# One scan instruction over both state halves of a step, in a Mamba and attention kernel whose order is planned ahead

## The chip, the cores and the metric

The kernel runs on 1 core of one Trainium2 chip. The metric is the device time of one launch in microseconds (us), as the median of several runs. Engines are named as in the profile: PE is TensorE (PEld its weight loads), DVE is VectorE, ACT is ScalarE, POOL is GpSimd and SP is SyncE, which here only issues DMAs.

## The reference, cut to what matters

The input x is 32 samples of 128 channels x 64 x 22. Each sample goes through a bidirectional Mamba block along its 22-long sequences (this is the part that the change touches), then a pairwise attention and a mixture of experts. The state recurrence is

```python
def step(h, inp):
    dt_l, B_l, C_l, u_l = inp
    dA = jnp.exp(dt_l[:, :, None] * A)
    h = dA * h + (dt_l * u_l)[:, :, None] * B_l[:, None, :]
    y = jnp.einsum('bds,bs->bd', h, C_l)
    return (h, y)
```

It runs for 256 inner channels and 16 states per channel, in two directions, over 64 sequences of length 22 per sample, with h = 0 at the start of each sequence.

## The kernel before

A sample's 64 sequences are cut into 3 chunks of 22, 21 and 21 sequences, so a chunk has w = 484 or 462 columns. A chunk in one direction is a unit (6 to a sample). A unit has 16 steps (`NG`); a step K handles 16 inner channels x 8 states on the 128 partitions, and the 16 states of a channel are two halves, j = 0 and 1 (`NSH` = 2). There are 32 x 6 x 16 = 3072 steps in a launch.

A step K is this chain of instructions:

- two DMAs into RR (line 742): dt and dt*u of the step's channels, copied to 8 partitions each, in a ring of 4;
- ACT, twice (line 893, `exp`, j = 0 and 1): dA = exp(A*dt) into the PSUM bank 2*(K%2)+j, w columns in each. It waits until step K-2 has been contracted (`hc_done`), since two steps share a pair of banks in turn. The first column of each sequence was set to 1e25 in dt, so dA is 0 there and the recurrence starts anew without a break in the instruction;
- POOL, once (line 836, `dbu`): DBU = (dt*u)*B for both halves in one instruction of 2w columns. It waits for both scans of step K-2;
- DVE, twice (line 1222, `scan`): the recurrence along w columns, in place in PSUM, for each half. The scan of half j waits for DBU of K and for the exp of half j (`da_ready`);
- DVE, once (line 1232, `con`): HC = h*C over both halves, 2w columns, from PSUM into a ring of 5 in SBUF;
- PE, every 4th step (lines 1031 and 1037, `add`): sums HC over the states into PSUM bank 4.

Around this chain run, for the next unit, the convolution and projections (PE lines 1049 to 1072, ACT lines 910 to 940, POOL 850 and 857, DVE 1253 and 1265), and for the former or current sample the output projection and norms (DVE 1205 to 1211, 1294), the attention (ACT 951 `th`: 512-wide tanh, by far the most numerous ACT instruction; PE 1085 and 1099; DVE 1276 to 1278) and the experts (PE 1177, POOL 844, DVE 1320 to 1346). Banks 5, 6 and 7 are shared by these.

Each engine executes its own instructions in a fixed order. That order is made when the program is built: `plan` declares for each job an engine, a duration in us, a due time in units of steps, and what it follows; `arrange` plays these through with one job at a time on each engine, always taking the ready job with the smallest due time, and writes down the order and the PSUM bank of each job. So an edit to one job's duration or to what it follows re-lays the order on all engines. The program's main body handles 4 samples (384 steps); it is built twice, once for the first 4 samples and once as the body of a loop that runs 7 times.

Of the kernel before, what the change touches and what calls it, by code (L numbers as in the profile page):

```python
# [9 lines left out]
ALU = mybir.AluOpType  # L10
ACT = mybir.ActivationFunctionType
AX = mybir.AxisListType

P = 128
# [10 lines left out]
def hybrid_kernel(nc, x, in_wT, conv_wT, conv_b, xproj_w, xprojT, dt_wT, dt_b, Alog, Dp, out_w, fuseT,  # L25
# [8 lines left out]
    CW = SEQ[0] * V  # L34
    SS = 8
    NSH = STATE // SS
# [5 lines left out]
    NHC = 5  # L42
# [15 lines left out]
    with ctx:  # L58
        def sb(name, shape, dt=F32):
            return ctx.enter_context(nc.sbuf_tensor(name, shape, dt))  # L60
# [44 lines left out]
        RR = sb("RR", [P, 2, 2, 2, CW])  # L105
        DT = sb("DT", [P, H2, CW])
        SP = sb("SP", [P, H2, CW])
        TH = sb("TH", [P, CW])
        DBU = sb("DBU", [P, 2, NSH, CW])
        CR = sb("CR", [P, 2, NSH, CW])  # L110
        HC = sb("HC", [P, NHC, NSH, CW])
        T12 = sb("T12", [P, TOK])
# [38 lines left out]

        ps = ctx.enter_context(nc.psum_tensor("ps", [P, 8, BANK], F32))

        DA_BANK, Y_BANK = 0, 4
        NEVER = 1e25
        SHARED = [5, 6, 7]

# [30 lines left out]
        def unit(u):  # L188
            c, d = divmod(u % UNITS, DIRS)
            return c, d, SEQ[c] * V  # L190

        def place(g):
            h, r = divmod(g, HALF)
# [208 lines left out]
        def body(n, S, prev, first=False):  # L402
# [88 lines left out]
            def plan():  # L491
                jobs = {}

                def add(key, engine, us, due, *follows, frees=None):
                    jobs[key] = (engine, us, due, [f for f in follows if f is not None], frees)

                if cur:
                    for K in range(STEPS):
                        u, g = divmod(K, NG)
                        fresh = K >= RINGK  # L500
                        for j in range(NSH):
                            add(("exp", K, j), "act", 0.58, K - 0.98 + 0.3 * j, K >= 2 and ("con", K - 2) or None,
                                fresh and ("load", K, 0) or None, ("exp", K, 0) if j else K and ("exp", K - 1, 1) or None)
                        add(("dbu", K), "pool", 2.15, K - 0.5, K >= 2 and ("scan", K - 2, 1) or None, K and ("dbu", K - 1) or None,
                            fresh and ("load", K, 1) or None, u and g == 0 and ("bl", u) or None)
                        for j in range(NSH):
                            add(("scan", K, j), "dve", 1.07, K + 0.3 * j, ("exp", K, j), ("dbu", K),
                                ("scan", K, 0) if j else K and ("scan", K - 1, 1) or None)
                        add(("con", K), "dve", 1.07, K + 0.8, ("scan", K, 1), u and g == 0 and ("cl", u) or None, K and ("con", K - 1) or None,
                            K >= NHC and ("add", (K - NHC) // QUAD) or None)  # L510
                    for u in range(S * UNITS):
                        for r in range(NG // QUAD):
                            b = NG // QUAD * u + r
                            half = r % (HALF // QUAD) == 0
                            add(("add", b), "pe", 1.8 + 0.95 * half, QUAD * b + 3.8, ("con", QUAD * b + QUAD - 1),
                                half and b and ("gate", (b - 1) // (HALF // QUAD)) or None, b and ("add", b - 1) or None)
                        for h in range(H2):
                            i = H2 * u + h
                            add(("gate", i), "dve", 0.57, HALF * (i + 1) + 1.21, ("add", HALF // QUAD * (i + 1) - 1),
                                u and ("z3", u, h) or None)  # L520
# [91 lines left out]
                for p in range(NP):  # L612
                    b, kt = passes[p]
                    a, e, lo = edges(p)
# [74 lines left out]
            with nc.Block() as block:  # L689
# [88 lines left out]
                def _(pool):  # L778
# [8 lines left out]
                    for key in order["pool"]:  # L787
# [38 lines left out]
                        if what == "dbu":  # L826
                            K = key[1]
                            u, g = divmod(K, NG)
                            c, d, w = unit(u)
                            if g == 0 and u >= 1:  # L830
                                pool.wait_ge(ld_b[u % 2], 16 * NSH * ((u + 1) // 2))
                            if K >= RINGK:
                                pool.wait_ge(ld_du[K % RINGK], 16 * (K // RINGK))
                            if K >= 2:
                                pool.wait_ge(scan_done, NSH * (K - 1))
                            pool.tensor_tensor(DBU[:, K % 2, :, 0:w],  # L836
                                               RR[:, K // 2 % 2, 1, g % 2, 0:w].unsqueeze(1).broadcast_to([P, NSH, w]),
                                               BR[:, u % 2, :, 0:w], ALU.mult).then_inc(dbu_done, 1)
                        if what == "gx":
# [41 lines left out]
                def _(act):  # L881
                    for key in order["act"]:
                        what = key[0]
                        if what == "exp":
                            _, K, j = key
                            u, g = divmod(K, NG)
                            c, d, w = unit(u)
                            hb, t, par = place(g)
                            if K >= RINGK and j == 0:
                                act.wait_ge(ld_dt[K % RINGK], 16 * (K // RINGK))  # L890
                            if K >= 2:
                                act.wait_ge(hc_done, K - 1)
                            act.activation(ps[:, DA_BANK + K % 2 * NSH + j, 0:w], RR[:, K // 2 % 2, 0, g % 2, 0:w], ACT.Exp,  # L893
                                           scale=aneg[:, d, HALF * hb + 2 * t + par, j:j + 1]).then_inc(da_ready, 1)
                        if what in ("x2", "z2"):
                            _, u, h = key
# [292 lines left out]
                def _(dve):  # L1189
# [23 lines left out]
                    for key in order["dve"]:  # L1213
                        what = key[0]
                        if what == "scan":
                            _, K, j = key
                            c, d, w = unit(K // NG)
                            if j == 0:
                                dve.wait_ge(dbu_done, K + 1)
                            dve.wait_ge(da_ready, NSH * K + j + 1)  # L1220
                            a = ps[:, DA_BANK + K % 2 * NSH + j, 0:w]
                            dve.tensor_tensor_scan(a, a, DBU[:, K % 2, j, 0:w], 0.0, ALU.mult, ALU.add).then_inc(scan_done, 1)  # L1222
                        if what == "con":
                            K = key[1]
                            u, g = divmod(K, NG)
                            c, d, w = unit(u)
                            dve.wait_ge(scan_done, NSH * (K + 1))
                            if g == 0 and u >= 1:
                                dve.wait_ge(ld_c[u % 2], 16 * NSH * ((u + 1) // 2))
                            if K >= NHC:  # L1230
                                dve.wait_ge(y_sum, (K - NHC) // QUAD + 1)
                            dve.tensor_tensor(HC[:, K % NHC, :, 0:w], ps[:, DA_BANK + K % 2 * NSH:DA_BANK + K % 2 * NSH + NSH, 0:w], CR[:, u % 2, :, 0:w],  # L1232
                                              ALU.mult).then_inc(hc_done, 1)
                        if what == "gate":
                            u, h = divmod(key[1], H2)
# [199 lines left out]
```

## Time and profile before

| | |
|---|---|
| median of 3 runs | 13712.06 us (13710.61 to 13730.85) |
| the profiled execution's own time | 13734.97 us |
| its span, first to last instruction | 13733.2 us |
| DVE busy | 11840.1 us, 86% |
| ACT busy | 11438.7 us, 83% |
| PE busy | 10715.1 us, 78% |
| POOL busy | 9731.9 us, 71% |

The profile is of one execution. An engine's busy time is the time in which at least one of its instructions was executing; the idle time of a group is the time in which its engine did nothing just before an instruction of that group, and it is put down to the instruction whose end released it.

### The profile page before, as it was taken

The numbers are of one execution on the slowest core, as the hardware profiler recorded it, in microseconds if no ns is written. First come the engines' busy times: TensorE is split into PE (matmuls) and PEld (weight loads), VectorE is DVE, ScalarE is ACT, GpSimd is POOL, SyncE is SP. The second block draws the span as 40 slices with busy tenths as digits, with TensorE's granted clock in tenths as the row PEclk, the third lists the DMA queues.
The fourth block names the chain that finished last, engine by engine and source line by source line (L and its number), as shares of the span: only waits on it lengthen the run. The fifth ranks groups of instructions, "written<-read, shape, count | busy, mean of one in ns | idle before, by whom it ended". The sixth has DMA issues, their size and how long they took to land. (4 is left out here: it accounts for less than half of the span.)

```text
span 13733.2 us, 195878 instructions
## 1 busy us (share of the span) xinstructions
PE 10715.1 (78%) x60204; PEld 4759.1 (35%) x60204; DVE 11840.1 (86%) x15542; ACT 11438.7 (83%) x21393; POOL 9731.9 (71%) x6199
## 2 busy tenths in 40 slices
PE   4777777787777777878777887788777887778776
PEld 1333333333333333333333333333333333333333
DVE  7898888888889888898888988889888888898883
ACT  4888888888888888888888888888888888888886
POOL 5777777776777777777677777677777777777773
PEclk7888888888888888888888888888888888888887
DMA  4555555555555545555455555555555555555552
GB/s 137 158 159 163 160 157 157 164 154 156 157 156 165 158 154 157 155 163 161 150 160 157 158 162 153 156 157 160 160 156 156 159 162 151 160 155 160 160 155 73
DMA packets 1470403, 2133.17 MB, mean 155 GB/s; under 512 B 85555, under 2 KB 1447916, under 8 KB 1469294
## 3 DMA queue, kind: packets, MB, share of 16 engines
q1 hardware_dynamic: 1469294, 2120.00, 51.3%
q8 instruction: 499, 8.18, 0.3%
q14 instruction: 610, 5.00, 0.1%
HBM read 1898.05 MB, written 221.65 MB: 154 GB/s over the span
## 5 line engine op out<-in xcount | busy, mean ns | idle before, releaser
L836 POOL TENSOR_TENSOR DBU<-RR,BR 128x924 f32<-128x924 f32 (+1 forms) x3072 | 6700.5, 2187 | 2987.8 <-DVE ps L1222 2219.4
L1222 DVE TENSOR_TENSOR_SCAN ps<-ps,DBU 128x484 f32<-128x484 f32 (+1 forms) x6144 | 6709.9, 1128 | 920.2 <-ACT ps L893 501.3
L951 ACT ACTIVATE THS<-GR,FC 128x512 f32<-128x512 f32 (+6 forms) x10752 | 5764.4, 598 | 214.9 <-PE ps L1085 198.1
L893 ACT ACTIVATE ps<-RR,aneg 128x484 f32<-128x484 f32 (+1 forms) x6144 | 3804.7, 642 | 925.0 <-DVE HC L1232 782.9
L1085 PE MATMUL ps<-THS,w2b 128*32 128x512 f32 (+8 forms) x21504 | 2624.2, 561 | 1249.2 <-ACT THS L951 1098.8
L1232 DVE TENSOR_TENSOR HC<-ps,CR 128x924 f32<-128x924 f32 (+1 forms) x3072 | 3479.3, 1134 | 102.7 <-PE ps L1037 17.9
L1037 PE MATMUL ps<-HC,sel 128*32 128x484 f32 (+1 forms) x12288 | 1708.5, 678 | 377.3 <-DVE HC L1232 376.9
L1085 PEld LDWEIGHTS ps<-THS,w2b 128*32 128x32 f32 x21504 | 561.4, 116 | 2596.4 <-ACT THS L951 1669.3
L1049 PE MATMUL ps<-XP,w_conv 128*128 128x462 f32 (+1 forms) x3088 | 1405.2, 599 | 60.7 <-PEq L1377 30.6
L844 POOL TENSOR_TENSOR PR<-PR,X3T 128x1024 f32<-128x1024 f32 x352 | 832.5, 2365 | 196.3 <-DMA PR<-hand_g 194.4
L1037 PEld LDWEIGHTS ps<-HC,sel 128*32 128x32 f32 x12288 | 421.8, 125 | 1547.7 <-issue 951.4
L1049 PEld LDWEIGHTS ps<-XP,w_conv 128*128 128x128 f32 x3088 | 582.8, 198 | 865.1 <-issue 722.5
L1177 PE MATMUL ps<-PR,ew 128*128 128x128 f32 x5632 | 821.1, 309 | 0.0
L1177 PEld LDWEIGHTS ps<-PR,ew 128*128 128x128 f32 x5632 | 796.7, 226 | 0.0
L1099 PE MATMUL ps<-XH,EX 128*128 128x129 f32 x4224 | 653.7, 313 | 28.7 <-DVE XC L1253 14.6
L1099 PEld LDWEIGHTS ps<-XH,EX 128*128 128x128 f32 x4224 | 588.2, 220 | 168.8 <-issue 84.5
L910 ACT ACTIVATE TH<-ps 128x462 f32<-128x462 f32 (+1 forms) x772 | 421.0, 545 | 269.7 <-PE ps L1056 122.4
L1031 PE MATMUL ps<-XC,diag 128*128 128x462 f32 (+1 forms) x768 | 548.5, 806 | 4.0 <-DVE G L1244 4.0
L959 ACT ACTIVATE EX<-ps,b2c 128x512 f32<-128x512 f32 (+3 forms) x672 | 392.6, 584 | 160.5 <-PE ps L1085 159.8
L1064 PE MATMUL ps<-XC,w_cp 128*40 128x462 f32 (+1 forms) x772 | 428.6, 687 | 122.7 <-DVE XC L1253 99.2
L1056 PE MATMUL ps<-XP,w_z 128*128 128x462 f32 (+1 forms) x772 | 450.3, 684 | 94.5 <-DVE T L1294 34.7
L850 POOL TENSOR_TENSOR DT<-DT,SP 128x462 f32<-128x462 f32 (+1 forms) x386 | 447.9, 1182 | 42.2 <-ACT SP L940 40.4
(130 smaller groups left out, 10319.3 us busy)
## 6 DMA issues: line engine op xcount, KB each, us to landing
RR<-hand SPq DMA_DIRECT2D x4096, 231.0 KB
RR<-hand SPq DMA_DIRECT2D x2056, 242.0 KB
PR<-hand_g SPq DMA_DIRECT2D x352, 512.0 KB, 6.6
BR<-hand_bc SPq DMA_DIRECT2D x256, 231.0 KB
CR<-hand_bc SPq DMA_DIRECT2D x256, 231.0 KB
hand<-DT SPq DMA_DIRECT2D x128, 462.0 KB, 5.1
hand<-SP SPq DMA_DIRECT2D x128, 462.0 KB, 5.9
BR<-hand_bc SPq DMA_DIRECT2D x130, 242.0 KB
```

What stands on the lines that cost most here:

```text
L836: pool.tensor_tensor(DBU[:, K % 2, :, 0:w], RR[:, K // 2 % 2, 1, g % 2, 0:w].unsqueeze(1).broadcast_to([P, NSH, w]), BR[:, u % 2, :, 0:w], ...
L844: pool.tensor_tensor(PR[:, :, :], PR[:, :, :], X3T[:, k * P:(k + 1) * P].unsqueeze(1).broadcast_to([P, EXPERTS, P]), ALU.mult).then_inc(gx ...
L893: act.activation(ps[:, DA_BANK + K % 2 * NSH + j, 0:w], RR[:, K // 2 % 2, 0, g % 2, 0:w], ACT.Exp, scale=aneg[:, d, HALF * hb + 2 * t + pa ...
L951: act.activation(THS[:, t % RING, 0:width(p, q)], GR[:, start_of(p, q):edges(p)[1]], ACT.Tanh, bias=FC[:, 16 * kt + 4 * q + r:16 * kt + 4 ...
L1031: pe.matmul(ps[:, Y_BANK, 0:w], diag[:, d, h, :], XC[:, u % 2, h, 0:w], start=True, stop=False, skip_group_check=True)
L1037: last = pe.matmul(ps[32 * t:32 * t + 32, Y_BANK, 0:w], sel[:, par, :], HC[:, (QUAD * b + i) % NHC, j, 0:w], start=False, stop=(QUAD * r + ...
L1049: pe.matmul(o, w_conv[:, d, t, h * P:(h + 1) * P], taken(d, c, t), start=(t == 0), stop=False)
L1085: pe.matmul(ps[32 * q:32 * q + 32, S, at:at + L], w2b[:, r, :], THS[:, (t + q) % RING, 0:L], start=(r == 0), stop=(r == 3), skip_group_che ...
L1099: last = pe.matmul(ps[:, A, 0:P + 1], EX[:, at:at + P], XH[:, kt, :], start=(kt == 0), stop=(kt == it))
L1177: pe.matmul(o, ew[:, e, :], PR[:, e, :], start=False, stop=False)
L1222: dve.tensor_tensor_scan(a, a, DBU[:, K % 2, j, 0:w], 0.0, ALU.mult, ALU.add).then_inc(scan_done, 1)
L1232: dve.tensor_tensor(HC[:, K % NHC, :, 0:w], ps[:, DA_BANK + K % 2 * NSH:DA_BANK + K % 2 * NSH + NSH, 0:w], CR[:, u % 2, :, 0:w], ALU.mult) ...
```

## The change

The two halves of a step are laid side by side: half 0 in columns 0 to w-1 and half 1 in columns w to 2w-1 of the pair of banks, seen as one row of 1024 columns (`DA`). With w = 462 the second half begins 50 columns ahead of the bank's end. DBU is laid out the same way. One scan instruction then goes over 2w columns; it waits for both exps and for DBU. The column at the start of the second half is the first of a sequence, where dA is 0, so nothing is carried from one half to the other. The two exps stay two instructions. In the plan, the two scan jobs of 1.07 us (due K and K+0.3) become one job of 2.0 us (due K) that follows the second exp.

```diff
-        DBU = sb("DBU", [P, 2, NSH, CW])
+        DBU = sb("DBU", [P, 2, NSH * CW])
...
-        DA_BANK, Y_BANK = 0, 4
+        Y_BANK = 4
+        DA = ps[:, 0:2 * NSH, :].rearrange("p (a j) n -> p a (j n)", j=NSH)
...
+        def halves(v):
+            return v.rearrange("p (j n) -> p j n", j=NSH)
...
-                        add(("dbu", K), "pool", 2.15, K - 0.5, K >= 2 and ("scan", K - 2, 1) or None, K and ("dbu", K - 1) or None,
+                        add(("dbu", K), "pool", 2.15, K - 0.5, K >= 2 and ("scan", K - 2) or None, K and ("dbu", K - 1) or None,
...
-                        for j in range(NSH):
-                            add(("scan", K, j), "dve", 1.07, K + 0.3 * j, ("exp", K, j), ("dbu", K),
-                                ("scan", K, 0) if j else K and ("scan", K - 1, 1) or None)
-                        add(("con", K), "dve", 1.07, K + 0.8, ("scan", K, 1), u and g == 0 and ("cl", u) or None, K and ("con", K - 1) or None,
+                        add(("scan", K), "dve", 2.0, K, ("exp", K, 1), ("dbu", K), K and ("scan", K - 1) or None)
+                        add(("con", K), "dve", 1.07, K + 0.8, ("scan", K), u and g == 0 and ("cl", u) or None, K and ("con", K - 1) or None,
...
-                                pool.wait_ge(scan_done, NSH * (K - 1))
-                            pool.tensor_tensor(DBU[:, K % 2, :, 0:w],
+                                pool.wait_ge(scan_done, K - 1)
+                            pool.tensor_tensor(halves(DBU[:, K % 2, 0:NSH * w]),
...
-                            act.activation(ps[:, DA_BANK + K % 2 * NSH + j, 0:w], RR[:, K // 2 % 2, 0, g % 2, 0:w], ACT.Exp,
+                            act.activation(DA[:, K % 2, w * j:w * (j + 1)], RR[:, K // 2 % 2, 0, g % 2, 0:w], ACT.Exp,
...
-                            _, K, j = key
+                            K = key[1]
                             c, d, w = unit(K // NG)
-                            if j == 0:
-                                dve.wait_ge(dbu_done, K + 1)
-                            dve.wait_ge(da_ready, NSH * K + j + 1)
-                            a = ps[:, DA_BANK + K % 2 * NSH + j, 0:w]
-                            dve.tensor_tensor_scan(a, a, DBU[:, K % 2, j, 0:w], 0.0, ALU.mult, ALU.add).then_inc(scan_done, 1)
+                            dve.wait_ge(dbu_done, K + 1)
+                            dve.wait_ge(da_ready, NSH * (K + 1))
+                            a = DA[:, K % 2, 0:NSH * w]
+                            dve.tensor_tensor_scan(a, a, DBU[:, K % 2, 0:NSH * w], 0.0, ALU.mult, ALU.add).then_inc(scan_done, 1)
...
-                            dve.wait_ge(scan_done, NSH * (K + 1))
+                            dve.wait_ge(scan_done, K + 1)
...
-                            dve.tensor_tensor(HC[:, K % NHC, :, 0:w], ps[:, DA_BANK + K % 2 * NSH:DA_BANK + K % 2 * NSH + NSH, 0:w], CR[:, u % 2, :, 0:w],
+                            dve.tensor_tensor(HC[:, K % NHC, :, 0:w], halves(DA[:, K % 2, 0:NSH * w]), CR[:, u % 2, :, 0:w],
```

The order of the instructions moves on every engine. Two places stand for it. In the listings the scan is printed under the name SCALAR_TENSOR_TENSOR with the operands ps<-ps,DBU, and x2 means two like instructions in a row. Line numbers of the changed kernel are 1 to 4 off.

**DVE, near the start of the loop body (three steps of an attention tail).** Before:

```order
L1222 SCALAR_TENSOR_TENSOR ps<-ps,DBU 128x484
L1244 TENSOR_TENSOR G<-ps,G 128x484
L1222 SCALAR_TENSOR_TENSOR ps<-ps,DBU 128x484
L1232 TENSOR_TENSOR HC<-ps,CR 128x968
L1222 SCALAR_TENSOR_TENSOR ps<-ps,DBU 128x484
L1276 TENSOR_SCALAR rc<-ps 128x1
L1277 RECIPROCAL rc<-rc 128x1
L1278 SCALAR_TENSOR_TENSOR T<-ps,rc,T 128x128
L1222 SCALAR_TENSOR_TENSOR ps<-ps,DBU 128x484
L1232 TENSOR_TENSOR HC<-ps,CR 128x968
```

The same steps with the change:

```order
L1223 SCALAR_TENSOR_TENSOR ps<-ps,DBU 128x968
L1245 TENSOR_TENSOR G<-ps,G 128x484
L1233 TENSOR_TENSOR HC<-ps,CR 128x968
L1223 SCALAR_TENSOR_TENSOR ps<-ps,DBU 128x968
L1277 TENSOR_SCALAR rc<-ps 128x1
L1278 RECIPROCAL rc<-rc 128x1
L1279 SCALAR_TENSOR_TENSOR T<-ps,rc,T 128x128
L1233 TENSOR_TENSOR HC<-ps,CR 128x968
```

The gate (line 1244) and the softmax division (1276 to 1278) stood between the two scans of a step; now they stand behind the whole scan. In the loop body 55 of the 384 steps had something between their two scans.

**ACT, in a unit with attention beside it, just ahead of the softplus of the next unit.** Line 893 (895 with the change) is the exp, 951 (953) the attention's tanh. Before:

```order
L893 ACTIVATE ps<-RR,aneg 128x462
L951 ACTIVATE THS<-GR,FC 128x512 x3
L893 ACTIVATE ps<-RR,aneg 128x462
L951 ACTIVATE THS<-GR,FC 128x512
L928 ACTIVATE SP<-ps 128x462
L929 ACTIVATE DT<-ps 128x462
L934 ACTIVATE SP<-SP 128x462
L940 ACT_TABLE_LOAD
L940 ACTIVATE SP<-SP 128x462 x2
L951 ACT_TABLE_LOAD
```

The same step with the change:

```order
L895 ACTIVATE ps<-RR,aneg 128x462
L953 ACTIVATE THS<-GR,FC 128x512
L895 ACTIVATE ps<-RR,aneg 128x462
L953 ACTIVATE THS<-GR,FC 128x512
L930 ACTIVATE SP<-ps 128x462
L931 ACTIVATE DT<-ps 128x462
L936 ACTIVATE SP<-SP 128x462
L942 ACT_TABLE_LOAD
L942 ACTIVATE SP<-SP 128x462 x2
L953 ACT_TABLE_LOAD
```

Three tanh stood between the two exps of this step and one stands there now. Over the loop body, other ACT work stands between the two exps of a step in 138 of 384 steps before and in 131 with the change. The table loads are 48 in the loop body in both.

## Rows read from the trace of the kernel before

**Rows 1.** The page: busy us, share of the span, instructions

```profile
PE 10715.1 (78%) x60204; PEld 4759.1 (35%) x60204; DVE 11840.1 (86%) x15542; ACT 11438.7 (83%) x21393; POOL 9731.9 (71%) x6199
```

**Rows 2.** Busy us of each engine in stretches of 71 us

```profile
4565.00:4636.00 71.00, 54.36 (x265) 20.25 (x265) 62.88 (x78) 62.04 (x107) 51.23 (x32) 0.78 0.55 166
4707.00:4778.00 71.00, 54.05 (x258) 18.72 (x256) 69.62 (x87) 66.51 (x112) 52.65 (x33) 0.83 0.53 154
4778.00:4849.00 71.00, 58.12 (x314) 24.80 (x314) 57.46 (x63) 69.32 (x119) 52.91 (x30) 0.86 0.55 179
5062.00:5133.00 71.00, 56.32 (x363) 29.86 (x355) 51.56 (x79) 47.08 (x102) 41.65 (x27) 0.84 0.45 143
```

**Rows 3.** Groups, shapes apart: busy us, mean ns of one; idle before, by releaser

```profile
L1222 DVE TENSOR_TENSOR_SCAN ps<-ps,DBU 128x462 f32<-128x462 f32 x4096 | 4409.2, 1113 | 648.9 <-ACT ps L893 380.4 <-POOL DBU L836 263.9
L1222 DVE TENSOR_TENSOR_SCAN ps<-ps,DBU 128x484 f32<-128x484 f32 x2048 | 2300.7, 1158 | 271.3 <-POOL DBU L836 149.8 <-ACT ps L893 120.9
L893 ACT ACTIVATE ps<-RR,aneg 128x462 f32<-128x462 f32 x4096 | 2508.8, 636 | 604.4 <-DVE HC L1232 551.8 <-DMA RR<-hand 45.8
```

**Rows 4.** Timeline of DVE: start us, us, engine line op, count

```profile
5001.41 2.13 DVE L1222 TENSOR_TENSOR_SCAN ps<-ps,DBU 128x462 f32<-128x462 f32 x2
5003.57 1.12 DVE L1232 TENSOR_TENSOR HC<-ps,CR 128x924 f32<-128x924 f32 x1
```

**Rows 5.** Waits: who waited for whom, us, times, longest

```profile
POOL DBU L836 <- DVE ps L1222: 2219.4, 1602, 6.2
ACT ps L893 <- DVE HC L1232: 782.9, 551, 8.2
DVE ps L1222 <- ACT ps L893: 501.3, 466, 7.6
DVE ps L1222 <- POOL DBU L836: 413.8, 176, 32.8
PE ps L1064 <- DVE XC L1253: 99.2, 64, 10.5
```

**Rows 6.** Timeline of ACT and DVE around one stall of ACT

```profile
5053.43 1.28 ACT L940 ACT_TABLE_LOAD   x1
5054.72 1.10 ACT L940 ACTIVATE SP<-SP 128x484 f32<-128x484 f32 x2
5055.84 1.28 ACT L893 ACT_TABLE_LOAD   x1
5057.14 2.36 ACT L893 ACTIVATE ps<-RR,aneg 128x462 f32<-128x462 f32 x4
5057.89 2.14 DVE L1222 TENSOR_TENSOR_SCAN ps<-ps,DBU 128x462 f32<-128x462 f32 x2 [4.63 <-ACT ps L893]
5060.06 1.12 DVE L1232 TENSOR_TENSOR HC<-ps,CR 128x924 f32<-128x924 f32 x1
5061.65 1.21 ACT L893 ACTIVATE ps<-RR,aneg 128x462 f32<-128x462 f32 x2
```

**Rows 7.** Timeline of DVE where other work stands between a step's scans

```profile
5096.10 1.16 DVE L1222 TENSOR_TENSOR_SCAN ps<-ps,DBU 128x484 f32<-128x484 f32 x1
5097.17 0.85 DVE L1205 BATCH_NORM_STATS2 st<-OB 128x6 f32<-128x128 f32 x4
5097.94 0.36 DVE L1209 BATCH_NORM_AGGREGATE mv<-st 128x2 f32<-128x6 f32 x4
5098.34 0.23 DVE L1211 TENSOR_SCALAR va<-mv 128x4 f32<-128x4 f32 x1
5098.48 1.16 DVE L1222 TENSOR_TENSOR_SCAN ps<-ps,DBU 128x484 f32<-128x484 f32 x1
```

**Rows 8.** Line 951, the attention's tanh: count, ns min/median/max

```profile
L951 ACT ACTIVATE THS<-GR,FC x10752: 304/700/746, 321.6 to 13655.1; 128x512 f32<-128x512 f32 x108, 128x384 f32<-128x384 f32 x18, 128x192 f32<-128x192 f32 x18, 128x320 f32<-128x320 f32 x15
```

## The prediction

> **What bounds the kernel now.** I read the page's busy shares first [rows 1]. The reader is to see that no engine is full: DVE 86%, ACT 83%, PE 78%, POOL 71%. Second, the stretches [rows 2]: in one DVE is busy 69.62 of 71 us, in the next ACT is busy 69.32, in others neither. The lead changes hands every few tens of us. Third, the groups and the waits [rows 3, 5], for who holds whom. DVE's scans wait for the exps (501.3 us, 466 times) and for DBU (413.8 us, 176 times); ACT's exps wait for the contraction two steps back (782.9 us, 551 times). So the chain that sets the end wanders over the four engines, and a microsecond taken from one of them is worth a part of a microsecond. I take that part from the busy times: the four add up to 10715.1 + 11840.1 + 11438.7 + 9731.9 = 43725.8 us [rows 1], the span is 13733.2, and if the chain passes through each engine in proportion to its work the **weight** is 13733.2 / 43725.8 = 0.314. Its bounds are 0 (the engine never leads) and 1 (it always does).
>
> **Term 1: the fixed cost of 3072 scans goes.** A scan of 462 columns takes 1113 ns and one of 484 takes 1158 [rows 3], so a column costs 45 / 22 = 2.045 ns and what doesn't grow with the columns is 1113 - 462 x 2.045 = 168 ns. One scan of 924 columns is then 168 + 924 x 2.045 = 2058 ns. Two in a row are a record of 2.13 us [rows 4], since the second starts before the first has ended. So the overlap is 2 x 1113 - 2130 = 96 ns, and the saving 168 - 96 = 0.072 us a step, at 484 columns too. DVE loses 3072 x 0.072 = 221 us of 11840. With the weight that is **-69 us**. Bounds: 0, if DVE never leads, and -221, at weight 1.
>
> The row shows that what a second scan costs beyond its columns is 0.072 us. The Trainium skill ("VectorE: DVE Perf Modes", section on the TRN2 errata) has it that the extra latency lies between instructions and is paid once for a large tile, and its cycle table gives a fixed 120 cycles for an operand in PSUM, 0.125 us at 0.96 GHz. By that rule, an estimate, the term would be 3072 x 0.125 x 0.314 = -121 us. The row decides, since it is the same instruction at the same place.
>
> **Term 2: the scan now waits for the second exp.** Before, the first scan could start as soon as the first exp was done. The clearest case is a stall of ACT [rows 6]: ACT loads a table, does the softplus and loads the exp's table again, DVE stands idle for 4.63 us, and its scan begins at 5057.89, 0.11 us behind the end of the first exp of four (5057.14 + 0.64, the duration by [rows 3]). With the change it must wait for the second. Four exps take 2.36 us, so one more is (2.36 - 0.64) / 3 = 0.57 us. In 466 cases DVE waited for an exp [rows 5]. 466 x 0.57 = 266 us, times the weight: **+83 us**. Bounds: 0, if in all these cases ACT leads anyway and DVE makes it up before anyone asks; and, where a tanh of 0.70 us [rows 8] stands between the two exps of a step (131 of 384 steps in the new order), the price is 1.27: 466 x 1.27 x 0.314 = +186. Only the step at which DVE takes the lead from ACT counts for the end; while ACT goes on leading, the whole row of steps is moved once and not again. Note that the gain of term 1 needs 0.57 / 0.072 = 8 steps in which DVE leads without a break to pay for one such wait.
>
> **Term 3: no work fits between the halves.** 55 of 384 steps had DVE work between their scans, as in [rows 7]. It now stands ahead of or behind 2.06 us of scan and not 1.07. Work that becomes ready at any moment waits half the piece in its way longer, 0.5 us. Who asks for such work at once is seen in the waits: the projection on PE waits for DVE's line 1253 64 times [rows 5]. 64 x 0.5 x 0.314 = **+10 us**. Bounds: 0, and 55 x 8 bodies x 1.0 x 0.314 = +138.
>
> **Term 4: POOL, PE and the DMAs.** The DBU instruction has the same 2w columns and the same wait, for the end of step K-2's scan. POOL waits for DVE 1602 times [rows 5], so it isn't the one that leads there, and the scan's end comes 0.07 us earlier than before where both exps are there: nothing. PE's sums wait for the contraction, not the scan. The exps write as many columns; at w = 462 the second one goes across the end of a bank, and the scan and the contraction read across it. No row of before shows an access across two banks. By the nearest rows (one bank: 2.045 ns a column for the scan) I take nothing for it; a bound is one more fixed cost of 168 ns a scan in the two thirds of steps with w = 462: 2048 x 0.168 x 0.314 = +108. Below nothing there is no way for it to go.
>
> **Term 5: the new order.** Scan and exp jobs have another duration and other forerunners in the plan, and every engine's order is re-laid. The number of table loads is the same, and so is the number of all other instructions. I take 0. How much an order is worth can be bounded from [rows 2]: among ten neighbouring stretches (the fullest, the emptiest and two more are shown) DVE's busy time goes from 51.56 to 69.62 us, 18 us apart, which is a scatter of about a third of that, 6 us. A body of 384 steps has 24 such stretches; were all drawn anew, their mean would scatter by 6 / sqrt(24) = 1.2 us, 2% of some 62. Most of the order is kept, as the two places shown tell, so I take half: 1%, or 137 us either way. This is the largest uncertainty.
>
> **Sum.** -69 + 83 + 10 + 0 + 0 = +24 us, 0.17%. The profiled execution took 13734.97 us, which becomes 13759. It was 23 us slower than the median of the runs (13712.06), so the median becomes about **13736 us**. About 0.2% is what a measurement of this kernel can tell from no change: the forecast is that the two parts of the change cancel.
>
> **The rivals.**
>
> *A, DVE is what limits, and the saving comes through.* For it: DVE is the fullest engine [rows 1] and nearly full in some stretches [rows 2]. Against: 1893 us of the span it is idle. With half of the saving through and no price for the wait: -110 us, 13602; in full, -221 us, 13491. Chance, with the new order falling well included: 31%.
>
> *B, the wait for the second exp outweighs the saving.* The mechanism is term 2 on DVE's line 1222: each time the lead goes from ACT to DVE, 0.57 to 1.27 us are lost. It decides once more than 69 / (0.57 x 0.314) = 385 of the waits behave so, or fewer where a tanh stands between the exps. At the upper price: -69 + 186 + 10 = +127 us, 13839. With the new order falling badly it comes to the same. For it: 466 waits already, and 551 of ACT for DVE, so that a late contraction is soon felt. Chance: 25%.
>
> *C, the change does less than it says.* An access across banks costs a fixed part again, and the saving is gone for w = 462: -69 x 1/3 + 83 + 10 = +70 us, 13782. Chance: 6%.
>
> *The forecast,* terms 1 and 2 cancelling to a few tenths of a per cent, 13670 to 13800 by itself: 38%.
>
> **How the numbers follow.** The forecast's own 0.38 lies around +0.17%: 0.08 of it faster by over 0.2%, 0.14 within, 0.16 slower. A gives 0.28 faster and 0.03 within, B 0.22 slower and 0.03 within, C 0.06 slower. Together 0.36 faster, 0.20 the same, 0.44 slower. The range: below it reaches past rival A at half the saving (13602) to 13590; above it takes in B's 13839 and a part of the scatter of term 5, to 13880. The full saving, and a new order worse than that, are left out, together 2 in 10. Cases of both signs hold much of the chance; the likeliest one's own range is 13670 to 13800.
>
> **What would show it.** In the changed kernel's profile: 3072 scans, mean near 2058 ns at 924 columns (2148 at 968), and DVE busy near 11620 us; a mean above 2130 would mean that crossing banks costs something. The wait of DVE's scan for the exp should grow from 501 us by some 250 to 450, while its wait for DBU stays near 414. POOL's and PE's busy times should stay. If instead the scan's wait for the exp stays near 500, term 2 is wrong and rival A follows. If the time goes up and the waits of the scan do not, the new order did it: then the waits of other DVE, ACT or PE lines must have grown.

## The result, and the profile after

The changed kernel takes 14054.42 us (median of 4 runs, 14041.40 to 14060.91) where the kernel before takes 13715.58 in the same comparison: a ratio of 1.0242, 95% interval 1.0230 to 1.0254. It is 339 us slower, far outside the range. The profiled execution has a span of 14051.2 us, against 13733.2.

The page of the changed kernel, the row that answers to [rows 1]:

```profile
PE 10795.3 (77%) x60204; PEld 4758.5 (34%) x60204; DVE 11834.1 (84%) x12470; ACT 11500.1 (82%) x21393; POOL 9746.5 (69%) x6199
```

DVE has 3072 instructions fewer, and its busy time is the same: 11834.1 against 11840.1 us. Its idle time, span less busy, went from 1893 to 2217 us, about the whole of the difference. PE's busy time, which was to stay, grew by 80 us at a mean granted clock of 0.835 where it was 0.842. The groups of the scan and the exp, shapes apart, for [rows 3]:

```profile
L1223 DVE TENSOR_TENSOR_SCAN ps<-ps,DBU 128x924 f32<-128x924 f32 x2048 | 4263.9, 2082 | 747.4 <-ACT ps L895 545.5 <-POOL DBU L838 199.7
L895 ACT ACTIVATE ps<-RR,aneg 128x462 f32<-128x462 f32 x4096 | 2513.7, 636 | 568.4 <-DVE HC L1233 526.9 <-DMA RR<-hand 24.5
L1223 DVE TENSOR_TENSOR_SCAN ps<-ps,DBU 128x968 f32<-128x968 f32 x1024 | 2226.0, 2174 | 673.0 <-ACT ps L895 428.5 <-POOL DBU L838 244.2
```

and the waits, for [rows 5]:

```profile
POOL DBU L838 <- DVE ps L1223: 2688.4, 1866, 5.7
DVE ps L1223 <- ACT ps L895: 973.9, 514, 31.8
ACT ps L895 <- DVE HC L1233: 713.6, 759, 5.2
DVE ps L1223 <- POOL DBU L838: 443.9, 180, 13.1
PE ps L1066 <- DVE XC L1254: 173.8, 84, 10.3
```

The reader is to see three things. The scans themselves lost 6709.9 - 6489.9 = 220 us of busy time (4409.2 + 2300.7 before). The wait of the scan for the exps grew from 501.3 to 973.9 us. And since DVE's total busy time did not fall, something else on DVE grew. Mostly it is these four lines, from the groups by line (us busy, mean ns of one), here of the changed kernel:

```profile
L1213 DVE TENSOR_SCALAR va<-mv 128x4 f32<-128x4 f32 (+1 forms) x288 | 193.6, 672 | 9.9
L1325 DVE TENSOR_TENSOR LP<-LG,MX 128x32 f32<-128x32 f32 (+1 forms) x96 | 145.4, 1514 | 3.3
L1343 DVE SCALAR_TENSOR_TENSOR LP<-RK,LP 128x32 f32<-128x32 f32 (+1 forms) x96 | 107.9, 1124 | 3.3
L1375 DVE TENSOR_SCALAR XP<-XL,gm,gsm 128x1408 f32<-128x1408 f32 x33 | 80.6, 2442 | 0.7 <-POOL gsm L880 0.7
```

and of the kernel before:

```profile
L1211 DVE TENSOR_SCALAR va<-mv 128x4 f32<-128x4 f32 (+1 forms) x288 | 164.8, 572 | 9.9
L1324 DVE TENSOR_TENSOR LP<-LG,MX 128x32 f32<-128x32 f32 (+1 forms) x96 | 62.7, 653 | 3.3
L1342 DVE SCALAR_TENSOR_TENSOR LP<-RK,LP 128x32 f32<-128x32 f32 (+1 forms) x96 | 43.4, 452 | 3.3
L1374 DVE TENSOR_SCALAR XP<-XL,gm,gsm 128x1408 f32<-128x1408 f32 x33 | 42.7, 1293 | 0.8 <-POOL gsm L878 0.7
```

Together 527.5 against 313.6 us, +214. One small line (`gsm<-gsm`, one column) fell by 28 us. The sums of groups are not to be taken from the engine's total one for one, since neighbouring records overlap: in e2 below the scans lose 221 us and the engine 123. An instruction of 32 columns that takes 1514 ns on the mean seems to wait inside its own record; e16 below tests this. The timeline of the changed kernel suggests for what (start us, us):

```profile
5729.33 2.17 DVE L1223 TENSOR_TENSOR_SCAN ps<-ps,DBU 128x968 f32<-128x968 f32 x1
5731.41 0.17 DVE L1321 TENSOR_TENSOR LG<-ps,rb 128x32 f32<-128x32 f32 x1
5731.65 2.23 POOL L838 TENSOR_TENSOR DBU<-RR,BR 128x968 f32<-128x968 f32 x1 [1.05 <-DVE ps L1223]
5731.84 2.08 DVE L1325 TENSOR_TENSOR LP<-LG,MX 128x32 f32<-128x32 f32 x1
5733.85 0.41 DVE L1336 TENSOR_TENSOR PR<-LG 128x256 f32<-128x256 f32 x1
```

The end of the scan released POOL's DBU; DVE's next instruction with both inputs in SBUF (line 1325) ended 0.04 us after DBU did. Line 1321 was over before DBU began and so shows nothing here; over the whole run its 96 executions, with an input in PSUM, took 171 to 193 ns, and 37 of them began while a DBU was running.

### The profile page after: what moved, and what is told of

The parts are those of the page before. It is cut to its first block and busy times, and to the rows that moved or that the text cites. A ratio compares the mean times of both kernels' runs of the same rounds, so it can differ in the third digit from the quotient of the medians.

```text
span 14051.2 us, 192806 instructions
## 1 busy us (share of the span) xinstructions
PE 10795.3 (77%) x60204; PEld 4758.5 (34%) x60204; DVE 11834.1 (84%) x12470; ACT 11500.1 (82%) x21393; POOL 9746.5 (69%) x6199
## 5 line engine op out<-in xcount | busy, mean ns | idle before, releaser
L1223 DVE TENSOR_TENSOR_SCAN ps<-ps,DBU 128x924 f32<-128x924 f32 (+1 forms) x3072 | 6489.9, 2113 | 1420.4 <-ACT ps L895 973.9
L1051 PE MATMUL ps<-XP,w_conv 128*128 128x462 f32 (+1 forms) x3088 | 1440.9, 611 | 75.0 <-PEq L1378 29.1
L1039 PEld LDWEIGHTS ps<-HC,sel 128*32 128x32 f32 x12288 | 381.4, 124 | 1698.8 <-issue 891.4
L1179 PE MATMUL ps<-PR,ew 128*128 128x128 f32 x5632 | 877.5, 323 | 0.0
L1179 PEld LDWEIGHTS ps<-PR,ew 128*128 128x128 f32 x5632 | 855.9, 240 | 0.0
L1033 PE MATMUL ps<-XC,diag 128*128 128x462 f32 (+1 forms) x768 | 510.2, 754 | 8.2 <-DVE G L1245 8.2
```

Source lines behind the costliest of these rows:

```text
L1033: pe.matmul(ps[:, Y_BANK, 0:w], diag[:, d, h, :], XC[:, u % 2, h, 0:w], start=True, stop=False, skip_group_check=True)
L1039: last = pe.matmul(ps[32 * t:32 * t + 32, Y_BANK, 0:w], sel[:, par, :], HC[:, (QUAD * b + i) % NHC, j, 0:w], start=False, stop=(QUAD * r + ...
L1051: pe.matmul(o, w_conv[:, d, t, h * P:(h + 1) * P], taken(d, c, t), start=(t == 0), stop=False)
L1179: pe.matmul(o, ew[:, e, :], PR[:, e, :], start=False, stop=False)
L1223: dve.tensor_tensor_scan(a, a, DBU[:, K % 2, 0:NSH * w], 0.0, ALU.mult, ALU.add).then_inc(scan_done, 1)
```

## The experiments

Ratios are against the kernel before on the same chip, with the 95% interval. Line numbers are those of each kernel.

### Order or instruction?

**e1: the changed order, executed as two scans.** The kernel before with the changed plan, and in the scan job:

```diff
+                            dve.wait_ge(dbu_done, K + 1)
+                            for j in range(NSH):
+                                dve.wait_ge(da_ready, NSH * K + j + 1)
+                                a = ps[:, DA_BANK + K % 2 * NSH + j, 0:w]
+                                dve.tensor_tensor_scan(a, a, DBU[:, K % 2, j, 0:w], 0.0, ALU.mult, ALU.add).then_inc(scan_done, 1)
```

> The changed plan (one scan job of 2.0 us that follows the second exp), so the changed order on every engine, but the job is executed as the two scans of before, in the old layout, the first waiting for the first exp alone. Theory 1, the wait of the one long scan for the second exp costs the time: near 13715, since that wait is gone. Theory 2, the new order costs it: 14050 to 14200, as the changed kernel plus the fixed cost of 3072 more scans.

Measured: 1.0223 (1.0206 to 1.0240). Theory 1 falls as the whole cause: with the wait gone, nearly all of the loss stays. The value, 14006 us, is 44 us under what theory 2 expected at the least: two scans for one did not add their fixed cost here.

**e2: the order of before, one scan.** The changed kernel with the plan of before, and

```diff
+                            _, K, j = key
+                            if j == 0:
+                                continue
                             dve.wait_ge(dbu_done, K + 1)
                             dve.wait_ge(da_ready, NSH * (K + 1))
```

> The plan and order of before, but the two scans of a step are one instruction in the new layout, which stands where the second scan stood and waits for both exps. Theory 1: near 14050, because the coarse wait is there. Theory 2: 13600 to 13740, because the order is the old one and only the two small terms of the prediction act.

Measured: 1.0091 (1.0074 to 1.0108), 13829.85 us. Between both theories: the order costs more, but the one scan costs 0.9% by itself. DVE's busy time is 11717.2 us here, 123 less than before.

The traces of these runs show where the order loses. Cut the loop's 384 steps at the ends of the contractions into its 24 units, as means of the seven turns: a turn takes 1684.0 us before, 1723.2 in the changed kernel, 1716.2 in e1 and 1693.7 in e2. The 24 differences to before run alike in e1 and the changed kernel (correlation 0.99) and much less so in e2 (0.45). Units change by -6.8 to +12.2 us in the changed kernel. The largest loss is in the 13th: 68.4 us before, 80.6 in the changed kernel, 79.7 in e1, 68.8 in e2. This is its start in one turn of the changed kernel (start us, us):

```profile
6073.94 0.46 POOL L870 TENSOR_TENSOR EX<-EX,above 128x128 f32<-128x128 f32 x1 [8.35 <-ACT EX L961]
6077.55 2.25 POOL L838 TENSOR_TENSOR DBU<-RR,BR 128x968 f32<-128x968 f32 x1 [3.16 <-issue]
6079.84 2.18 DVE L1223 TENSOR_TENSOR_SCAN ps<-ps,DBU 128x968 f32<-128x968 f32 x1 [8.34 <-POOL DBU L838]
```

of the kernel before:

```profile
5930.35 0.46 POOL L868 TENSOR_TENSOR EX<-EX,above 128x128 f32<-128x128 f32 x1 [3.67 <-ACT EX L959]
5932.16 2.24 POOL L836 TENSOR_TENSOR DBU<-RR,BR 128x968 f32<-128x968 f32 x1 [1.35 <-issue]
5934.43 2.23 DVE L1222 TENSOR_TENSOR_SCAN ps<-ps,DBU 128x484 f32<-128x484 f32 x2 [1.93 <-POOL DBU L836]
```

and of e1:

```profile
6033.14 0.46 POOL L866 TENSOR_TENSOR EX<-EX,above 128x128 f32<-128x128 f32 x1 [6.78 <-ACT EX L957]
6036.95 2.24 POOL L834 TENSOR_TENSOR DBU<-RR,BR 128x968 f32<-128x968 f32 x1 [3.35 <-issue]
6039.23 2.23 DVE L1220 TENSOR_TENSOR_SCAN ps<-ps,DBU 128x484 f32<-128x484 f32 x2 [7.54 <-POOL DBU L834]
```

On POOL an attention job stands ahead of the step's DBU and waits for ACT's exp of the attention (line 959, 961 with the change). In the new order ACT has other work ahead of that exp, among it an expert output that itself waits 2.04 us for PE (line 1004; before, line 1002 came after the exp). So POOL stands still, DBU comes late and DVE idles for 8.34 us and not 1.93. What holds DBU for the last 3.16 us the profile doesn't name. This is one place of many; the others were not followed.

**e3: before, each scan job declared 1.0 us long in the plan instead of 1.07.**

> The kernel before with one number of the plan changed: each scan job is declared 1.0 us long instead of 1.07. The instructions are the same, only their order differs. If re-laying the order by chance is worth little, 13715 within 0.3%. If the order scatters as the prediction's term 5 has it or more, anywhere from 13500 to 14100; near 14050 would say that the declared duration alone does it.

Measured: 1.0109 (1.0092 to 1.0126). The instructions are those of before, and re-laying their order cost 1.1%.

**e4: the changed kernel, its scan job declared 2.1 us instead of 2.0.**

> The changed kernel with its scan job declared 2.1 us long instead of 2.0, about what it really takes. Theory 1: within 0.3% of 14054, since every scan still waits for both exps. Theory 2 with an order that is bad by chance: it moves by more than 0.5%, up or down. Theory 2 with a cause that every order of this plan has: within 0.5% of 14054.

Measured: 1.0150 (1.0133 to 1.0167), 0.9% better than the changed kernel by a number in the plan alone. So a good part of the 2.4% is how this one order fell.

### The 0.9% in the old order, taken apart

**e5: both scans where the second stood, each with its own wait.** As e1's loop over j, but in the plan of before, at j = 1 alone (`if j == 0: continue`).

> The order of before, two scans a step, but both stand where the second one stood, each with its own wait as before. It shows the placement alone: in the 55 of 384 steps with DVE work between the scans the first scan now comes behind that work. If the loss of the run with the old order and one scan (+122 us) is placement: near 13830. If it is the wait for the second exp: within 30 us of 13707.

**e6: as e5, and both wait for both exps.**

```diff
-                                dve.wait_ge(da_ready, NSH * K + j + 1)
+                                dve.wait_ge(da_ready, NSH * (K + 1))
```

> As the run before it, and the first scan waits for both exps. What it is slower by is the wait for the second exp alone. If that wait is the cause: 13850 to 13950, since the run with one scan pays it as well (13830) and has the fixed cost of a second scan taken off (69 us by the prediction's term 1). If the wait is worth nothing: as the run before it, and the single scan must then have cost time by itself.

Measured: e5 1.0033 (1.0020 to 1.0046), e6 1.0122 (1.0102 to 1.0142). With e2 this is a ladder: the place +0.33%, the wait for the second exp +0.89%, one instruction for two -0.31%. In us, of some 13700: +45, +122, -43. By the two intervals of each step the first is uncertain by 18 us, the second by 33 and the third by 36. The waits of DVE's scan in the three show the same, e5, e6 and e2 in turn:

```profile
DVE ps L1224 <- ACT ps L893: 413.9, 395, 9.5
```

```profile
DVE ps L1224 <- ACT ps L893: 708.1, 519, 30.9
```

```profile
DVE ps L1227 <- ACT ps L897: 725.9, 576, 32.8
```

**e7: e2 with the exps of a step together**, both at the first one's place on ACT:

```diff
+                            if j == 1:
+                                continue
...
+                            for j in range(NSH):
+                                act.activation(DA[:, K % 2, w * j:w * (j + 1)], RR[:, K // 2 % 2, 0, g % 2, 0:w], ACT.Exp,
...
```

> The old order with one scan (13830 before this edit), and the second exp of a step stands directly behind the first, so that no tanh lies between the exps of a step (138 of 384 steps had something there). If the lateness of the second exp is what the one scan pays for, a large part of the 122 us comes back: 13740 to 13790. If not, 13830 or more.

**e8: before, with the same edit.**

> The control: the kernel before, two scans, with the exps of a step together. Here the second exp has 1.02 us of the first scan as cover, so by theory 1 it gains little or nothing: 13690 to 13730; the work that the exp is moved ahead of comes 0.6 us later.

Measured: e7 1.0028 (1.0016 to 1.0040), down from 1.0091; e8 0.9996 (0.9986 to 1.0006). One scan gets 0.6% back when no tanh lies between its two exps; two scans get nothing that can be told from zero. With e5 to e6, that shows the mechanism of term 2 in the old order. In e7 the scan's wait for the exp is

```profile
DVE ps L1230 <- ACT ps L900: 508.4, 482, 31.4
```

against 725.9 in e2.

### The order: chance, or the one job?

**e9, e10: before with 1.04 and 1.10 us declared for each scan job. e11, e12: the changed kernel with 2.05 and 2.14 for its one.**

> The kernel before with each scan job declared 1.04 us. Re-laid by the declared duration alone (1.00 gave 1.0109). Theory A, the order of before is a well-fallen one among many and each new order costs about a per cent: 1.003 to 1.015. Theory B, re-laying is harmless on average: 0.995 to 1.005.

> As the run before it, with 1.10 us. Theory A: 1.003 to 1.015. Theory B: 0.995 to 1.005.

> The changed kernel with its scan job declared 2.05 us (2.0 gave 1.0242, 2.1 gave 1.0150). If one scan has to pay 0.9% (as in the old order) and a re-laid order a per cent by chance, such kernels lie about 1.012 to 1.025. If the one job makes every order bad by itself, all of them lie above 1.02.

> As the run before it, with 2.14 us, the sum of the two jobs before. 1.012 to 1.025, and again above 1.02 if the one job itself makes the orders bad.

| plan | declared us | ratio (95% interval) |
|---|---|---|
| two jobs | 1.07 (before) | 1 |
| two jobs | 1.00 | 1.0109 (1.0092 to 1.0126) |
| two jobs | 1.04 | 1.0055 (1.0034 to 1.0076) |
| two jobs | 1.10 | 1.0067 (1.0041 to 1.0092) |
| one job | 2.00 (the change) | 1.0242 (1.0230 to 1.0254) |
| one job | 2.05 | 1.0081 (1.0059 to 1.0104) |
| one job | 2.10 | 1.0150 (1.0133 to 1.0167) |
| one job | 2.14 | 1.0207 (1.0185 to 1.0228) |

Every new order of the same two scans is slower than the old one, by 0.77% on the mean of three. The four of one scan have a mean of 1.0170, 0.93% above that, with a standard error of 0.4 from the scatter of the orders; e2 gave 0.91% for the one scan in the old order. A declared duration nearer to the measured one doesn't help by itself: 2.10 and 2.14 lie nearer to the 2.08 and 2.17 us of the two widths than 2.00 does and 2.05 is faster than both. e11 came out below its expected 1.012. So the 2.42% is read as 0.9% for the one scan, 0.8% that any re-laying cost against an order that had fallen well, and 0.7% by which this order fell worse than its family. The spread within the one-job family (1.6%) is larger than any of the three. These parts are a description of means and not causes shown one by one, and they do not add up in every order: in the changed order itself, one scan for two cost only 0.0242 - 0.0223 = 0.2% (e1), with an uncertainty as large, so one can as well say 2.2% for that order and 0.2% for the rest.

**e13, e14: exps as one planned job of 1.2 us, one scan job of 2.05 and 2.10. e15: the same exp job, two scan jobs.**

```diff
-                        for j in range(NSH):
-                            add(("exp", K, j), "act", 0.58, K - 0.98 + 0.3 * j, K >= 2 and ("con", K - 2) or None,
-                                fresh and ("load", K, 0) or None, ("exp", K, 0) if j else K and ("exp", K - 1, 1) or None)
+                        add(("exp", K), "act", 1.2, K - 0.98, K >= 2 and ("con", K - 2) or None,
+                            fresh and ("load", K, 0) or None, K and ("exp", K - 1) or None)
```

> One scan job of 2.05 us as in a run above (1.0081), and the two exps of a step are one job of 1.2 us in the plan too, executed one behind the other. If the wait for the second exp is what one scan pays, and together exps give 0.6% back as in the old order (1.0091 to 1.0028), this lies 0.3 to 1% below 1.0081, give or take the scatter of an order: 0.995 to 1.008. If it is 1.008 or more, keeping the exps together doesn't pay in a plan that knows of it.

> As the run before it, with 2.10 us for the scan job (1.0150 without the joined exps). By the same account 1.003 to 1.014.

> The control: joined exp job, two scan jobs of 1.07 us as before. Two scans gain nothing from joined exps (0.9996 in the old order) and a re-laid order costs about 0.8% on the mean: 1.002 to 1.015.

Measured: e13 1.0125 (1.0105 to 1.0145), e14 1.0114 (1.0094 to 1.0134), e15 1.0074 (1.0051 to 1.0097). e13 missed: it is 0.4% slower than e11, its like without the joined exps, where 0.3 to 1% faster was expected. e14 is 0.4% faster than e4. One pair each way is inconclusive beside the scatter of orders. Against the control the one scan costs 0.45% with joined exps (mean 1.0120), where it cost 0.93% with separate ones; this agrees with e7 less e8 (0.32%) but rests on three orders.

### What stretches DVE's small instructions?

**e16: the changed kernel with DBU computed for 32 columns of each half only** (the rest stays zero).

```diff
-                            pool.tensor_tensor(halves(DBU[:, K % 2, 0:NSH * w]),
-                                               RR[:, K // 2 % 2, 1, g % 2, 0:w].unsqueeze(1).broadcast_to([P, NSH, w]),
-                                               BR[:, u % 2, :, 0:w], ALU.mult).then_inc(dbu_done, 1)
+                            pool.tensor_tensor(halves(DBU[:, K % 2, 0:NSH * 32]),
+                                               RR[:, K // 2 % 2, 1, g % 2, 0:32].unsqueeze(1).broadcast_to([P, NSH, 32]),
+                                               BR[:, u % 2, :, 0:32], ALU.mult).then_inc(dbu_done, 1)
```

> The changed kernel, but POOL's DBU covers 32 columns of each half only; the rest of DBU stays zero, so the outputs are not the reference's. It shows what stretches DVE's small instructions between SBUF tiles (lines 1325, 1343 and 1213 take 145, 108 and 194 us in all in the changed kernel, against 63, 43 and 165 before). If they are held up by a DBU instruction that runs at the same time on POOL, they fall to nearly their shortest: 0.2 us each, so lines 1325 and 1343 to 18 to 30 us in all. If something else holds them, they stay above 80. The time itself tells little, as POOL has far less to do: below 14054, perhaps 13700 to 13950.

Measured in one run: 13627.73 us, and the lines, from the groups of e16 on DVE:

```profile
L1223 DVE TENSOR_TENSOR_SCAN ps<-ps,DBU 128x924 f32<-128x924 f32 (+1 forms) x3072 | 6490.5, 2113 | 1373.2 <-ACT ps L895 1237.5 <-POOL DBU L838 132.5
...
L1213 DVE TENSOR_SCALAR va<-mv 128x4 f32<-128x4 f32 (+1 forms) x288 | 61.4, 213 | 9.9
L1343 DVE SCALAR_TENSOR_TENSOR LP<-RK,LP 128x32 f32<-128x32 f32 (+1 forms) x96 | 19.7, 205 | 3.3
L1325 DVE TENSOR_TENSOR LP<-LG,MX 128x32 f32<-128x32 f32 (+1 forms) x96 | 18.3, 190 | 3.3
```

Line 1325 fell from 145.4 to 18.3 us, 1343 from 107.9 to 19.7, 1213 from 193.6 to 61.4, with the order the same, while the scans (an input in PSUM) did not move: 6489.9 and 6490.5. So POOL's DBU holds up DVE's small SBUF instructions. Line 1375 fell only from 80.6 to 57.3 us, above the 42.7 of before, so DBU isn't the whole of it there: in the changed kernel POOL's product for the experts (line 846) was running at the start of 24 of its 33 executions, where before that was the shorter line 804, and the median went from 1.01 to 2.12 us. The Trainium skill ("GPSIMD Engine Reference", section Specifications) says that POOL's SBUF interfaces are shared with VectorE and that DVE instructions in a 2-port perf mode or with two SBUF inputs contend; line 1325 has two such inputs, and the trace agrees. Line 1213 has one input tile and is held up too; whether it is one of the first kind no run here tells. The run's own time says little, since POOL is busy for 5.7 ms less.

**e17: e7 with the one scan where the first stood. e18: e8 with both scans there.** In e17 one number changes against e7, `if j == 1: continue` for `if j == 0`. e18 is e8 with e5's loop over both scans, at j = 0 alone; so against e8 the second scan moves forward to the first.

> The old order, exps of a step together, one scan, which now stands where the first scan stood (in the run with exps together it stood where the second one did, 1.0028). In the 55 of 384 steps with DVE work between the scans, that work now comes behind the scan, whose end has just released the next DBU on POOL. If small DVE work is held up by the DBU that a scan's end releases, lines of small instructions take longer in all than at the second's place (there 116 + 46 + 68 us for the norm's addition, the router's subtraction and its masked product): 280 us or more for the three. If the place doesn't matter for that, about 230. The time: 1.000 to 1.008.

> The control with two scans, both where the first stood, exps together: the same three lines again 280 us or more if the place decides (132 + 45 + 43 in the run with two scans and exps together). The time between 1.000 and 1.010.

Measured: e17 1.0023 (1.0013 to 1.0033) against e7's 1.0028, e18 1.0029 (1.0016 to 1.0043) against e8's 0.9996. The three lines named add up to 234.7 and 245.3 us, not to 280 or more: missed. A fourth line moved, in e17 against e7:

```profile
L1354 DVE TENSOR_TENSOR LP<-LP,MX 128x32 f32<-128x32 f32 (+1 forms) x96 | 134.6, 1402 | 3.3
```

```profile
L1354 DVE TENSOR_TENSOR LP<-LP,MX 128x32 f32<-128x32 f32 (+1 forms) x96 | 64.4, 670 | 3.3
```

70 us more, and in e18 against e8 it is 134.0 against 63.2 us. The traces show which executions: 47 of the 96 stood between the two scans in e8 and took 0.19 us each; in e18 the same 47 stand behind both scans, whose end releases DBU, and take 1.69 us, and in e17 behind the one scan 1.68 us. So the place decides for this line. The changed kernel has the same: of line 1325's 96 executions 31 stand behind a whole scan with only two small instructions between, and take 1.97 us each, 61 of its 145 us; before, 8 stood as close behind a scan, at 0.19 us. For the rest of the 214 us the place was not followed. How much of the 2.4% the 214 us are is not known, and it isn't most: e13 has 515 us in the four lines and is 1.25% slower than before, e12 has 423 us and is 2.07% slower.

The granted clock doesn't rank the runs either: it is 0.837 in e15 (1.0074) and in e12 (1.0207), and 0.834 in e1. By the weight of 0.314, an estimate, PE's 80 us of more busy time are worth 25 of the 339; no run takes this apart.

No kernel of the study that does all the work beats the one before by more than the comparison can tell.

## Why the prediction was wrong

- **The sign and the size.** The forecast was +24 us, and the answer is +339. Slower had 0.44, as the likeliest of the three signs, but the range ended at 13880. What is out of it is term 5.
- **Term 5, the new order** (taken as 0, with 137 us either way) is the step that failed. Between e2 and the changed kernel, one scan in both, the order is worth 0.0242 - 0.0091 = 1.51%, 207 us; between e5 and e1, two scans in both, 0.0223 - 0.0033 = 1.90%, 260 us. The working drew the scatter of an order from how much DVE's load differs between stretches of one order, which holds no wait of one engine for another, and the place followed above lost by such waits. Two assumptions were wrong besides: that the scatter is centred on zero (three new orders of the unchanged work all cost 0.55 to 1.09%), and that it is halved since most of the order is kept (the one-job family alone spans 1.6%).
- **Term 2, the wait for the second exp** had the right mechanism and was too small: +83 taken, +122 measured (e5 to e6, give or take 33), inside the bound of 186. The wait grew by 473 us in the changed kernel where 250 to 450 was named.
- **Term 1, the fixed cost,** was too large on the engine: DVE was to lose 221 us and lost 123 (e2). In time it was -69 taken, -43 measured (e6 to e2), which its 36 us of uncertainty don't tell apart. One scan of 924 columns takes 2082 ns, not 2058: the two scan shapes now give (2174 - 2082) / 44 = 2.09 ns a column, and the 2.045 came from a difference of 22 columns only. From the start of the scans to the start of the contraction it was 2.16 us [rows 4], and it is now 2.12 (5057.63 to 5059.75), so a step gains 0.04 us and not 0.072. 3072 x 0.04 = 123 us, just what DVE's busy time lost in e2; 43 of 123 is a weight of 0.35, near the 0.314 that was taken, but with 36 us of uncertainty in the 43 it doesn't confirm it. The cycle table of the Trainium skill ("VectorE: DVE Perf Modes", section on the TRN2 errata) would have been further off, at -121, an estimate.
- **Term 3, no work between the halves:** +10 taken, +45 measured (e5, give or take 18), within its bound of 138.
- **Term 4, POOL:** "nothing" missed something that isn't a wait: POOL's DBU holds up DVE inside its instructions. The trace of before had it (line 1324 with a mean of 653 ns for 32 columns) and it was not read. That the banks cost nothing holds: 147 ns fixed (1113 - 462 x 2.09) and 924 x 2.09 make 2078, and 2082 was measured. That term spoke of w = 462 alone, but with w = 484 the second half crosses the banks' border too; rival C was priced on a wrong count, and it did not come.
- **Rival B** was right in mechanism and was put at +127 us; in the old order it is +125 (1.0091). That the two agree is in part luck: the terms behind them are -69 + 186 + 10 there and -43 + 122 + 45 here. In the changed order one scan costs 0.2% against two (e1), give or take as much, so there B is not what made the 2.4%.

The start and end of the new scan, from DVE's timeline of the changed kernel:

```profile
5057.63 2.09 DVE L1223 TENSOR_TENSOR_SCAN ps<-ps,DBU 128x924 f32<-128x924 f32 x1 [0.65 <-POOL DBU L838]
5059.75 1.12 DVE L1233 TENSOR_TENSOR HC<-ps,CR 128x924 f32<-128x924 f32 x1
```

## What to carry to other kernels

Where a planner lays the order, price an edit in two parts, the instruction and the re-laying, and measure them apart by executing the old order with the new instruction; three new orders of the same instructions cost 0.8% on the mean here. That would follow if the old order had once been chosen by its time, which the record doesn't tell. Joining two instructions that take their inputs from another engine saves the fixed cost of one (0.04 us here) and loses the cover that the first gave to the second's input: it pays only where the inputs are there already, or are made to come together (1.0091 to 1.0028).

## What the hardware showed that was not expected

A DVE instruction of 32 columns between SBUF tiles took up to 2.2 us while POOL ran an elementwise product of 968 columns, and 0.19 us with that product cut to 64. It shows as busy time and not as a wait. The row of that line in the changed kernel (count, ns min/median/max):

```profile
L1325 DVE TENSOR_TENSOR LP<-LG,MX x96: 192/2016/2168, 414.9 to 13990.5; 128x32 f32<-128x32 f32 x64, 128x24 f32<-128x24 f32 x32
```

The median was 854 ns before. So an engine's busy time can stay level (11840.1 and 11834.1 us) while its main instructions lose 220 us of their own.
